# A four-column high part, value products and value multiplies moved ahead in each block, and the end of the first expert tiles in another order

## The chip, the cores and the metric

One core of a Trainium2 chip runs the kernel. The metric is the device time of one execution in microseconds (us), as the median of the runs. Engines are named as the profile names them: PE (TensorE, its matmuls) and PEld (its weight loads), DVE (VectorE), ACT (ScalarE), POOL (GpSimd), SP (SyncE, here a DMA queue).

## The reference

Two layers on x of 2 x 1024 tokens of 128 features. Each layer normalizes x, then adds an attention and an expert network of the normalized x. What the change touches is the end of layer 0's experts and the attention of layer 1:

```python
# layer 0, experts: one expert of 8 for each token, hidden 512
h = gelu(einsum('td,edh->teh', xf, w1)); y = einsum('teh,ehd->ted', h, w2)
out = einsum('te,ted->td', one_hot(argmax(logits)), y)
...
x = x + L0_attn(xn) + L0_ffn(xn)
xn = layernorm(x)
# layer 1, attention: 16 heads of 8, two causal windows of 16 keys
A = einsum('bshd,bsjhd,bskhd->bshjk', Q, K_win, Kp_win) / sqrt(8)    # masked where a window begins before token 0
P = softmax(A over the 256 pairs (j, k))
Z = einsum('bshjk,bsjhd,bskhd->bshd', P, V_win, Vp_win)
out = layernorm(Z @ Wo.T + x) * gamma + beta
```

## The kernel before, in words

Every engine has an instruction stream of its own, written out by hand, and the streams meet at semaphores. The order of the work is that of the code; nothing is planned at build time.

**Layer 1's attention** runs over 128 blocks (BLOCKS), each of 16 tokens of one of the two sequences (b = n % 2); a pair p of blocks has the same 16 positions. For a block n:

- PE `masks(n)` (L1636) writes the mask into two banks of PSUM out of a ring of three pairs (SRING), once the exponential of block n-3 has freed them; `scores(n, 0)` and `scores(n, 1)` (L1648) add the scores.
- DVE `key_max(n)` (L2181) takes the maximum over one window, PE `turn_max(n)` (L1661) turns that maximum by a product with the identity into `ps[:, 6]`, and DVE `max_parts(n)` takes the rest of the maximum over 32 columns (L2192, result -M of 4 columns a row in PSUM) and makes bf16 parts of it: the rows of the low half need -M minus its high part, the others -M itself. L2196 writes the high part, for 4 x 32 columns, times a column that is 1 in the low rows and 0 elsewhere; L2197 subtracts it.
- PE `shift(n)` (L1669) adds the parts to the scores, ACT `window_exp(n)` (L1153) takes the exponential, PE `value_products(n)` (L1685, two halves of 8 matmul records) sums the probabilities times the values and the probabilities themselves into `ps[:, 7]`.
- DVE `times_values(n)` (L2210) multiplies the first half by the values, ACT `take_sums(n)` (L1162) copies the second. Both free bank 7, and `value_products(n + 1)` waits for `take_sums(n)`. POOL's `window_sums` (L830 to L835), `products` (L812) and `values_spread` (L820) are done for each pair.
- After every 16 blocks DVE's `quotients` takes a reciprocal and a product (L2218, L2219), at n = 30, 46, ..., 126 and once more behind the loop's last block.
- In pairs 2 to 17 POOL also issues one scattering DMA each (L651).

PE's iteration n is, before: masks(n), scores(n), shift(n-2), turn_max(n-1), value_products(n-3). DVE's is key_max(n), max_parts(n-1), times_values(n-3), quotients where due. ACT's is window_exp(n-1), one key copy (L1145), take_sums(n-2).

**Layer 0's experts** run over 24 tiles of 128 tokens (MTILES). In PE's step n stand the turning of tile n+1 (L1516), the hidden product of n (L1522) and the result product of n-1 (L1532). In DVE's step n stand the copy of the turned tile n+1 (L2075), the copy of the result n-1 (L2072), and then what `beside_m0(n)` has: parts added to x_tok in steps 0 to 15, and `add_results(c)` for the four tiles of chunk c in steps 19 and 20 (RESULTS_AT), each with its four L2092 statistics. Step 20 ends with `stats1(0)`, six small operations (L2099 to L2104) that give the variance of sequence 0. POOL stores each result by an indirect DMA (L680); behind the store of tile 21 it waits for that variance and computes the norm's scale (L693 to L695, the middle one a power), and stores tiles 22 and 23 after that. `norms1(0)` (L2128), which waits for the scale, stands behind DVE's whole tile loop; ACT norms the other half of the sequence. Then PE turns the normed rows (`turn_xn1`, L1569), and the projections of layer 1 follow (`values_and_gate`, L1588; `setup_product`, L1576), in the banks that the tiles have used. SP loads the results of chunks 2 and 3 once all 24 tiles are stored.

Of the kernel before, what the change touches and what calls it, by code (L numbers as in the profile page):

```python
# [28 lines left out]
BF16 = mybir.dt.bfloat16  # L29
I32 = mybir.dt.int32  # L30
ALU = mybir.AluOpType
# [3 lines left out]
P = 128  # L35
# [5 lines left out]
NCH = N // CH  # L41
# [45 lines left out]
PROJECT_FROM = 4  # L87
M0_BY_ACT = 16
FIRST_RUN_TILES = 15
RESULTS_AT = 19  # L90
NORM_TILES = (0, 0) + (1,) * 9 + (0, 0)
EW = HID + FT * D
EWB = EW + FT
# [27 lines left out]
def chain(ins, steps):  # L121

    ins.then_inc(steps.sem, 1)
    steps.n += 1
    steps.eng.wait_ge(steps.sem, steps.n)
# [58 lines left out]
def build(nc, ctx, a, out):  # L184
    def sb(name, shape, dt=F32):
        return ctx.enter_context(nc.sbuf_tensor(name, shape, dt))
# [150 lines left out]
    sum2, at = carve(at, [P, B * 2 * TB, 2])  # L337
    assert at <= ARENA
    cmax = sb("key_max", [P, 2, NG * TB])
    hi_of_low = sb("block_max_hi_of_low_rows", [P, 2, HG, WIN], BF16)  # L340
    mparts = sb("block_max_parts", [P, 2, HG, WIN], BF16)
    low_part = sb("low_part_rows", [P, 1])
    head_cols = sb("head_columns", [P, 2 * HG])
# [275 lines left out]
    def _(pool):  # L619
# [35 lines left out]
        def send_results(tag):  # L655

            if tag == "m1":
                pool.wait_ge(sem("b2_in"), 16)

            def add_b2(n):  # L660

                pool.wait_ge(sem("tile_ys_ready"), n + 1)
                pool.wait_ge(sem("b2_taken"), n - FIRST_TILE[tag] + 1)
                pool.tensor_tensor(ys[:, n % ER, :], ys[:, n % ER, :], b2_now[:, n % 2], ALU.add) \
                    .then_inc(sem("b2_added"), 1)

            def take_b2(n):

                e = pool.value_load(tile_expert[0:1, n:n + 1], min_val=0, max_val=E - 1)
                pool.tensor_copy(b2_now[:, n % 2], b2_rows[:, bass.ds(e * D, D)]).then_inc(sem("b2_taken"), 1)  # L670

            def send(turn, u):
                if tag == "m1":
                    add_b2(turn * XR + u)
                    if turn * XR + u + 1 < FIRST_TILE[tag] + MTILES:
                        take_b2(turn * XR + u + 1)
                    pool.wait_ge(sem("b2_added"), turn * XR + u - FIRST_TILE[tag] + 1)
                else:
                    pool.wait_ge(sem("tile_ys_ready"), turn * XR + (u + 1))
                pool.indirect_dma_start(  # L680
                    out=ys_d[tag][:, :],
                    out_offset=bass.IndirectOffsetOnAxis(ap=xs[:, u % XR, D:DI].bitcast(I32), axis=0),
                    in_=ys[:, u % ER, :], in_offset=None).then_inc(sem(f"tile_ys_stored{u % ER}"), 16)


            if tag == "m1":
                take_b2(FIRST_TILE[tag])
            for n in range(FIRST_TILE[tag], FIRST_TILE[tag] + MTILES):
                send(n // XR, n % XR)
                if n == MTILES - 3:  # L690
                    L = lnb[:, 0]
                    pool.wait_ge(sem("ln_var"), B + 2)
                    chain(pool.tensor_scalar(L[:, 3], L[:, 3], 1.0 / D, LN_EPS, ALU.mult, ALU.add), st)  # L693
                    chain(pool.tensor_tensor(L[:, 6], L[:, 3], minus_half[:, 0:MT], ALU.pow), st)
                    pool.tensor_tensor(L[:, 1], L[:, 0], L[:, 6], ALU.mult).then_inc(sem("ln_scale"), 1)  # L695
                if n == FIRST_TILE["m1"] + LOOP_FROM["m1"] - 2:
                    pool.wait_ge(sem("ln_var"), B + 2 + B)
                    chain(pool.tensor_scalar(col[:, 3, :], col[:, 3, :], 1.0 / D, LN_EPS, ALU.mult, ALU.add), st)
                    pool.tensor_tensor(col[:, 3, :], col[:, 3, :], minus_half[:], ALU.pow).then_inc(sem("ln_scale"), 1)
# [494 lines left out]
    def _(pe):  # L1194
# [399 lines left out]
        turn_xn1(1)  # L1594
        for k in range(VPB):
            values_and_gate(k)
        setup_product("Wkp", 0)
        setup_product("Wk", 0)
        setup_product("Wq", 0)
# [90 lines left out]
        for n in range(BLOCKS + 3):  # L1690
            if n < BLOCKS:
                masks(n)
                scores(n, 0)
                scores(n, 1)
            if 2 <= n <= BLOCKS + 1:
                shift(n - 2)
            if 1 <= n <= BLOCKS:
                turn_max(n - 1)
            if n >= 3:
                value_products(n - 3)  # L1700

        def project(n):

# [17 lines left out]
    def _(dve):  # L1721
# [363 lines left out]
        def add_results(c):  # L2085

            v = slice(4 * c, 4 * c + 4)
            dve.wait_ge(sem("parts_added"), NT)
            dve.wait_ge(sem(f"results_in{c}"), 16)
            chain(dve.tensor_tensor(x_tok[:, v, :], x_tok[:, v, :], tmp_tok[:, v, :], ALU.add), st)  # L2090
            for t in range(4 * c, 4 * c + 4):
                last = dve.bn_stats(stats[:, t, :], x_tok[:, t, :])  # L2092
            chain(last, st)
# [13 lines left out]
        def beside_m0(i):  # L2107

            if i < NT:
                add_part(i)  # L2110
            elif RESULTS_AT <= i < RESULTS_AT + QH:
                add_results(i - RESULTS_AT)
                if i == RESULTS_AT + QH - 1:
                    stats1(0)

        tile_copies(TileCopies(dve, "m0", times_one, ln2_affine), FIRST_TILE["m0"], 0, "m0", beside=beside_m0)

        def norms1(b):

            L = lnb[:, b]  # L2120
            if b == 0:
                dve.wait_ge(sem("ln_scale"), B + 2)
            else:
                dve.wait_ge(sem("ln_std"), B + 2)
                chain(dve.reciprocal(L[:, 6], L[:, 4]), st)
                dve.tensor_tensor(L[:, 1], L[:, 0], L[:, 6], ALU.mult).then_inc(sem("ln_scale"), 1)
            for t in range(MT // 2):
                last = dve.tensor_scalar(xn_tok[:, b * MT + t, :], x_tok[:, b * MT + t, :], L[:, 0, t:t + 1],  # L2128
                                         L[:, 6, t:t + 1], ALU.add, ALU.mult)
            last.then_inc(sem("xn1_ready"), 1)  # L2130

        def setup_dve(name, c):

# [12 lines left out]
                            ps[:, full, 0:rest * (D + E)].rearrange("p (t d) -> p t d", d=D + E)[:, :, D:D + E]) \  # L2146
                .then_inc(sem("logits_taken"), 1)

        norms1(0)
        take_logits(0)  # L2150
        add_results(2)
        add_results(3)
        stats1(1)
        setup_dve("Wkp", 1)
        setup_dve("Wk", 1)
# [29 lines left out]
        def max_parts(n):  # L2185

            dve.wait_ge(sem("win_max_in_psum"), n + 1)
            if n >= 2:
# [4 lines left out]
                .then_inc(sem("win_nmax"), 1)  # L2193
            dve.wait_ge(sem("win_nmax"), n + 1)
            spread_nM = nM.unsqueeze(2).broadcast_to([P, HG, WIN])
            chain(dve.tensor_scalar(hi_of_low[:, two], spread_nM, low_part[:], None, ALU.mult), st)  # L2196
            dve.tensor_tensor(mparts[:, two], spread_nM, hi_of_low[:, two], ALU.subtract) \  # L2197
                .then_inc(sem("win_mparts"), 1)

        dve.wait_ge(sem("setup_by_act"), setup_count(len(SETUP) - 1, "A"))  # L2200
# [21 lines left out]
        for n in range(BLOCKS + QLAG + 1):  # L2222
            if n < BLOCKS:
                key_max(n)
            if 1 <= n <= BLOCKS:
                max_parts(n - 1)
            if 3 <= n < BLOCKS + 3:
                times_values(n - 3)
            if n >= QLAG + CHUNK and (n - QLAG) % CHUNK == 0:
                quotients((n - QLAG) // CHUNK - 1)  # L2230
        chain(dve.tensor_tensor(x_tok[:], x_tok[:], row(rows["L1_attn_beta"][:]), ALU.add), st)
# [84 lines left out]
```

## Time and profile before

| | |
|---|---|
| median of 3 runs | 988.48 us (986.4 to 992.54) |
| profiled execution, its own time | 990.46 us |
| its span, first to last instruction | 988.7 us |
| mean granted clock of TensorE over the span | 0.946 of full |
| PE busy | 899.5 us (91%) |
| DVE busy | 809.3 us (82%) |
| ACT busy | 616.8 us (62%) |
| POOL busy | 454.8 us (46%) |
| first expert tiles' last steps | about 497 to 510 us from the span's start |
| layer 1's attention blocks | about 547 to 912 us |

The span plus 1.76 us around it is the execution's own time. Busy shares are averages over stages with different limits, so the stages are read one by one: by the chain of work that ended last, by the instructions in order of time, and by who waited for whom.

### The profile page before, as it was taken

Reading aid. Unit: us, or ns where it says so; the run is one execution under the profiler, and the core shown is the slowest. Engines: PE = TensorE matmul, PEld = TensorE weight load, DVE = VectorE, ACT = ScalarE, POOL = GpSimd, SP = SyncE. Lnnn points to the kernel's source line nnn. Section 1 sums busy time; section 2 is a strip of 40 time slices with the busy share of each in tenths; the row PEclk is TensorE's granted clock in tenths of the full one; section 3 lists DMA queues with packets and bytes.
Section 4 is the critical chain, followed back from the end, with each engine's and each line's share of the span. In section 5 each row is a group of like instructions: output and inputs, shape, how many; then the busy total and the mean of one; then the engine's idle time right before and its main releaser. Section 6 shows DMA issues by size and latency. Waiting matters only on the chain.

```text
span 988.7 us, 21855 instructions
## 1 busy us (share of the span) xinstructions
PE 899.5 (91%) x7985; PEld 451.9 (46%) x7985; DVE 809.3 (82%) x1733; ACT 616.8 (62%) x936; POOL 454.8 (46%) x722
## 2 busy tenths in 40 slices
PE   4879999999999999987987899999999999997983
PEld 2312222222222223477974455555555555553973
DVE  6588999999999997474735888899899998996576
ACT  7656777777777777631355566565666656564941
POOL 3033000100001002343541499997878778786594
PEclk9578999999999999976998999999999999998997
DMA  3334821020212000152227111100000000001113
GB/s 89 100 90 115 144 80 53 23 73 6 70 33 75 2 2 3 38 162 55 65 77 221 34 36 35 36 29 27 25 26 27 24 27 24 27 19 34 39 41 104
DMA packets 71148, 54.12 MB, mean 55 GB/s; under 512 B 8931, under 2 KB 65235, under 8 KB 71043
## 3 DMA queue, kind: packets, MB, share of 16 engines
q1 hardware_dynamic: 67971, 47.25, 17.7%
q0 software_dynamic: 3072, 5.48, 1.8%
q8 instruction: 65, 1.06, 0.4%
q14 instruction: 40, 0.33, 0.1%
HBM read 38.73 MB, written 13.69 MB: 53 GB/s over the span
## 4 chain that ended last, share of the span: by engine, by line
PE 67%; DVE 11%; POOL 10%; issue 6%; ACT 3%; DMA 1%; POOLq 1%; SPq 1%; DVEq 0%; ACTq 0%
PE ps L1320 13%; PE ps L1303 11%; PE ps L1685 9%; PE ps L1270 8%; PE ps L1648 8%; PE ps L1661 3%; PE ps L1636 3%; DVE mx_halves L1846 2%; PE ps L1669 2%; PE ps L1522 2%; PE ps L1532 2%; POOL arena L830 1%; DVE z_and_den L2218 1%; POOL arena L812 1%; DVE key_max L2181 1%
## 5 line engine op out<-in xcount | busy, mean ns | idle before, releaser
L1846 DVE TENSOR_REDUCE mx_halves<-ps 128x1 f32<-128x512 f32 x512 | 328.6, 686 | 24.1 <-PE ps L1270 20.7
L1027 ACT ACTIVATE arena<-ps 128x1024 f32<-128x1024 f32 x256 | 248.1, 1021 | 96.0 <-PE ps L1303 96.0
L2181 DVE TENSOR_REDUCE key_max<-ps 128x64 f32<-128x1024 f32 x128 | 156.5, 1224 | 26.1 <-PE ps L1648 18.6
L1320 PE MATMUL ps<-arena 128*32 128x512 f32 x1024 | 137.2, 608 | 0.0
L1153 ACT ACTIVATE arena<-ps 128x1024 f32<-128x1024 f32 x128 | 131.1, 1024 | 9.7 <-PE ps L1669 7.8
L1303 PE MATMUL ps<-arena 123*128 123x512 bf16 x512 | 135.3, 387 | 0.1
L1648 PE MATMUL ps<-arena 64*128 64x256 f32 x1024 | 132.0, 377 | 1.1 <-POOL arena L812 1.0
L1162 ACT ACTIVATE xnT_and_red<-ps 128x256 f32<-128x256 f32 x128 | 49.2, 384 | 130.5 <-DVE xnT_and_red L2210 130.5
L731 POOL CAST max_parts<-neg_max 128x16 bf16<-128x16 f32 x16 | 3.1, 193 | 268.5 <-DVE neg_max L1835 268.5
L1270 PE MATMUL ps<-arena 48*128 48x512 bf16 x512 | 103.0, 403 | 12.8 <-DVE mx_halves L1846 10.8
L1648 PEld LDWEIGHTS ps<-arena 64*128 64x128 f32 x1024 | 97.7, 187 | 10.2 <-ACT arena L1145 2.4
L1270 PEld LDWEIGHTS ps<-arena 48*128 48x128 bf16 x512 | 24.6, 93 | 168.6 <-DVE mx_halves L1846 154.7
L830 POOL TENSOR_TENSOR arena<-xnT_and_red 128x512 f32<-128x512 f32 x64 | 81.3, 1270 | 6.8 <-ACT xnT_and_red L1162 6.8
L1685 PE MATMUL ps<-arena 128*32 128x256 f32 x1024 | 81.1, 387 | 2.3 <-ACT xnT_and_red L1162 1.8
L1685 PE MATMUL ps<-arena,quad_rows 128*32 128x256 f32 x1024 | 81.4, 383 | 0.0
L812 POOL TENSOR_TENSOR arena<-arena 128x512 f32<-128x512 f32 x64 | 69.3, 1083 | 9.1 <-DVE arena L2136 9.1
L820 POOL TENSOR_TENSOR arena<-arena,quad_rows 128x256 f32<-128x256 f32 x64 | 46.7, 729 | 51.6 <-PE ps L1685 46.6
L680 POOL DMA_INDIRECT m_results<-arena x48 | 50.3, 1047 | 39.8 <-DVE arena L2072 34.2
L1303 PEld LDWEIGHTS ps<-arena 123*128 123x128 bf16 x512 | 40.5, 99 | 61.3 <-ACT arena L1027 23.0
L1145 ACT ACTIVATE arena<-arena,head_columns 128x256 f32<-128x256 f32 x128 | 63.0, 499 | 0.1
L1522 PE MATMUL ps<-arena 128*128 128x128 f32 x384 | 55.6, 290 | 5.4 <-DVE arena L2072 4.5
L1669 PE MATMUL ps<-spread_max,block_max_parts 64*128 64x512 bf16 x256 | 49.0, 378 | 11.4 <-DVE block_max_parts L2197 11.4
(322 smaller groups left out, 1323.9 us busy)
## 6 DMA issues: line engine op xcount, KB each, us to landing
arena<-v_padded SPq DMA_DIRECT2D x128, 64.0 KB
arena<-in_L_ffn_w SPq DMA_DIRECT2D x2, 2048.0 KB, 9.0
arena<-in_L_ffn_w SPq DMA_DIRECT2D x16, 256.0 KB, 6.7
m_tokens_sorted<-xnT_and_red SPq DMA_DIRECT2D x2, 1548.0 KB, 16.2
arena<-m_tokens_sorted SPq DMA_DIRECT2D x48, 64.5 KB, 1.9
arena<-q_parts SPq DMA_DIRECT2D x32, 96.0 KB
arena<-q_parts SPq DMA_DIRECT2D x80, 32.0 KB
arena<-k_parts SPq DMA_DIRECT2D x24, 96.0 KB
```

The source lines that it names most:

```text
L812: pool.tensor_tensor(qk[:, p % PRING], q.unsqueeze(3).broadcast_to([P, B, TB, W]), kw, ALU.mult) \
L830: chain(pool.tensor_tensor(sum8, of[:, :, 0:8], of[:, :, 8:16], ALU.add), st)
L1027: act.activation(probs[:, k % 2, 2 * pair:2 * pair + 2, :], ps[:, 2 * pair:2 * pair + 2, :], ACT.Exp, scale=SCALE) \
L1153: act.activation(wprobs[:, n % 2].rearrange("p g s j -> p (g s j)"), ps[:, 2 * (n % SRING):2 * (n % SRING) + 2, :].rearrange("p a n -> p ( ...
L1270: pe.matmul(ps[:, ring_bank(r + half), :], Qs[side, slot, (qh * HG + h) * CH + q * P:(qh * HG + h) * CH + (q + 1) * P], keys[side, slot, a ...
L1303: mm = pe.matmul(ps[:, SC + h, :], Ks[0:SK, slot, h * T + m * P:h * T + (m + 1) * P], Qs[0:SK, slot, (qh * HG + h) * CH:(qh * HG + h + 1) ...
L1320: mm = pe.matmul(ps[32 * h:32 * h + 32, YB, :], Vg[:, G % RING, m, h, :], probs[:, n % 2, h, :], start=m == 0, stop=m == MT - 1)
L1522: m = pe.matmul(ps[:, 1 + u % ER, f * P:(f + 1) * P], wcur[:, u % ER, f * P:(f + 1) * P], xsT[:, u % ER, :], start=True, stop=True)
L1648: mm = pe.matmul(ps[:, 2 * (n % SRING) + x, g2 * TB * W:(g2 + 1) * TB * W], kdiag[side, c % 2, i, g2 * HG * WIN:(g2 + 1) * HG * WIN], qk[s ...
L1685: mm = pe.matmul(ps[32 * g:32 * g + 32, SUMS, part * TB * W:(part + 1) * TB * W], lhs, wprobs[:, n % 2, g].rearrange("p s j -> p (s j)"), ...
L1846: dve.tensor_reduce(mxh[:, X % 2, i % 2, i // 2:i // 2 + 1], ps[:, ring_bank(r), :], AX, ALU.max, negate=True).then_inc(sem("ring_taken"), 1)
L2181: dve.tensor_reduce(cmax[:, n % 2].rearrange("p (g s) -> p g s", s=TB), ps[:, t:t + 2, :].rearrange("p a (g s j) -> p (a g) s j", s=TB, j= ...
```

## The change

Four edits:

1. `hi_of_low` has 4 columns a row instead of 4 x 32. L2196 writes 4 values, and L2197 reads them broadcast.
2. PE's iteration n of the blocks is masks, scores, shift(n-2), value_products(n-3), turn_max(n-1).
3. DVE's iteration n is key_max(n), times_values(n-3), max_parts(n-1), quotients where due.
4. At the end of the first expert tiles: RESULTS_AT is 18, the addition and the statistics of a chunk stand in steps of their own (additions in 18 and 20, statistics in 19 and 21, stats1(0) in 21), `norms1(0)` stands in step 22, before the last two results are copied; POOL computes the scale behind the store of tile 20; and PE waits for the copies of all 24 results before it writes the first `setup_product`.

```diff
-RESULTS_AT = 19
+RESULTS_AT = 18
...
-    hi_of_low = sb("block_max_hi_of_low_rows", [P, 2, HG, WIN], BF16)
+    hi_of_low = sb("block_max_hi_of_low_rows", [P, 2, HG], BF16)
...
-                if n == MTILES - 3:
+                if n == MTILES - 4:
                     L = lnb[:, 0]
                     pool.wait_ge(sem("ln_var"), B + 2)
...
             values_and_gate(k)
+        pe.wait_ge(sem("tile_ys_ready"), FIRST_TILE["m0"] + MTILES)
         setup_product("Wkp", 0)
...
                 shift(n - 2)
+            if n >= 3:
+                value_products(n - 3)
             if 1 <= n <= BLOCKS:
                 turn_max(n - 1)
-            if n >= 3:
-                value_products(n - 3)
...
             chain(dve.tensor_tensor(x_tok[:, v, :], x_tok[:, v, :], tmp_tok[:, v, :], ALU.add), st)
+
+        def results_stats(c):
+
             for t in range(4 * c, 4 * c + 4):
                 last = dve.bn_stats(stats[:, t, :], x_tok[:, t, :])
             chain(last, st)
...
-            elif RESULTS_AT <= i < RESULTS_AT + QH:
-                add_results(i - RESULTS_AT)
-                if i == RESULTS_AT + QH - 1:
+            elif RESULTS_AT <= i < RESULTS_AT + 2 * QH:
+                c, by = divmod(i - RESULTS_AT, 2)
+                if by == 0:
+                    add_results(c)
+                else:
+                    results_stats(c)
+                if i == RESULTS_AT + 2 * QH - 1:
                     stats1(0)
-
-        tile_copies(TileCopies(dve, "m0", times_one, ln2_affine), FIRST_TILE["m0"], 0, "m0", beside=beside_m0)
+            elif i == RESULTS_AT + 2 * QH:
+                norms1(0)
...
-        norms1(0)
         take_logits(0)
-        add_results(2)
-        add_results(3)
+        for c in range(QH, NCH):
+            add_results(c)
+            results_stats(c)
...
-            chain(dve.tensor_scalar(hi_of_low[:, two], spread_nM, low_part[:], None, ALU.mult), st)
-            dve.tensor_tensor(mparts[:, two], spread_nM, hi_of_low[:, two], ALU.subtract) \
+            chain(dve.tensor_scalar(hi_of_low[:, two], nM, low_part[:], None, ALU.mult), st)
+            dve.tensor_tensor(mparts[:, two], spread_nM,
+                              hi_of_low[:, two].unsqueeze(2).broadcast_to([P, HG, WIN]), ALU.subtract) \
                 .then_inc(sem("win_mparts"), 1)
...
                 key_max(n)
+            if 3 <= n < BLOCKS + 3:
+                times_values(n - 3)
             if 1 <= n <= BLOCKS:
                 max_parts(n - 1)
-            if 3 <= n < BLOCKS + 3:
-                times_values(n - 3)
```

## Rows read from the trace of the kernel before

**Rows 1.** The page, part 4: the chain that ended last, by engine.

```profile
PE 67%; DVE 11%; POOL 10%; issue 6%; ACT 3%; DMA 1%; POOLq 1%; SPq 1%; DVEq 0%; ACTq 0%
```

**Rows 2.** The chain, 699 to 712 us: start, length (us), what.

```profile
700.77 0.86 PE ps L1685 x16
...
703.39 0.96 PE ps L1685 x16
```

**Rows 3.** Timeline of one block: start, length (us), instruction, [idle before].

```profile
701.79 1.03 PE L1648 MATMUL ps<-arena 64*128 64x256 f32 x8
...
702.65 0.38 PE L1669 MATMUL ps<-spread_max,block_max_parts 64*128 64x512 bf16 x2
...
702.75 0.38 ACT L1162 ACTIVATE xnT_and_red<-ps 128x256 f32<-128x256 f32 x1 [0.88 <-DVE xnT_and_red L2210]
702.87 1.23 DVE L2181 TENSOR_REDUCE key_max<-ps 128x64 f32<-128x1024 f32 x1
...
702.96 0.43 PE L1661 MATMUL ps<-ident,key_max 128*32 128x128 f32 x8
...
703.25 0.19 PEld L1685 LDWEIGHTS ps<-arena 128*32 128x32 f32 x8
703.28 0.64 PE L1685 MATMUL ps<-arena 128*32 128x256 f32 x8
...
704.01 0.29 DVE L2192 TENSOR_REDUCE ps<-ps 128x4 f32<-128x128 f32 x1
...
704.28 0.39 PE L1636 MATMUL ps<-mask_toks,mask_keys 64*128 64x512 bf16 x2
...
704.33 0.35 DVE L2196 TENSOR_SCALAR block_max_hi_of_low_rows<-ps,low_part_rows 128x128 bf16<-128x128 f32 x1
...
704.51 1.03 PE L1648 MATMUL ps<-arena 64*128 64x256 f32 x8
...
704.72 0.29 DVE L2197 TENSOR_TENSOR block_max_parts<-ps,block_max_hi_of_low_rows 128x128 bf16<-128x128 f32 x1
704.93 0.41 DVE L2210 TENSOR_TENSOR xnT_and_red<-ps,arena 128x256 f32<-128x256 f32 x1
```

**Rows 4.** Timeline where a reciprocal stands between two blocks.

```profile
720.96 0.41 DVE L2210 TENSOR_TENSOR xnT_and_red<-ps,arena 128x256 f32<-128x256 f32 x1
...
721.29 1.74 DVE L2218 RECIPROCAL z_and_den<-z_and_den 128x256 f32<-128x256 f32 x1
...
723.45 1.21 DVE L2181 TENSOR_REDUCE key_max<-ps 128x64 f32<-128x1024 f32 x1
...
725.29 0.29 DVE L2197 TENSOR_TENSOR block_max_parts<-ps,block_max_hi_of_low_rows 128x128 bf16<-128x128 f32 x1
...
725.63 0.10 PEld L1669 LDWEIGHTS ps<-spread_max,block_max_parts 64*128 64x128 bf16 x2 [1.85 <-DVE block_max_parts L2197]
```

**Rows 5.** Timeline: the reciprocal of four such stretches later.

```profile
899.55 1.74 DVE L2218 RECIPROCAL z_and_den<-z_and_den 128x256 f32<-128x256 f32 x1
```

**Rows 6.** Timeline: POOL's scattering DMAs of two pairs that follow each other.

```profile
605.07 1.01 POOL L651 DMA_INDIRECT m_tokens_sorted<-tmp_tok,m_slot  x1 [0.15 <-issue]
...
610.91 1.01 POOL L651 DMA_INDIRECT m_tokens_sorted<-tmp_tok,m_slot  x1 [0.15 <-issue]
```

**Rows 7.** Groups by line and shape, DVE: busy us, mean ns of one.

```profile
L2196 DVE TENSOR_SCALAR block_max_hi_of_low_rows<-ps,low_part_rows 128x128 bf16<-128x128 f32 x128 | 44.9, 351 | 4.5
...
L1965 DVE TENSOR_SCALAR run_places<-run_places 128x8 f32<-128x8 f32 x1 | 0.2, 231 | 0.0
```

**Rows 8.** Timeline of the end of the first expert tiles.

```profile
505.27 0.97 POOL L680 DMA_INDIRECT m_results<-arena  x1 [1.71 <-DVE arena L2072]
...
508.70 0.21 POOL L693 TENSOR_SCALAR first_norm_columns<-first_norm_columns 128x8 f32<-128x8 f32 x1
...
512.35 1.06 PE L1569 MATMUL ps<-ident,xn_tok 128*128 128x128 f32 x8 [2.27 <-DVE xn_tok L2128]
...
512.48 0.98 POOL L680 DMA_INDIRECT m_results<-arena  x1 [0.30 <-issue]
```

More of the change, by code:

```diff
@@ L2130, in norms1 @@
             last.then_inc(sem("xn1_ready"), 1)
+        tile_copies(TileCopies(dve, "m0", times_one, ln2_affine), FIRST_TILE["m0"], 0, "m0", beside=beside_m0)
         def setup_dve(name, c):
```

## The prediction, made before the changed kernel ran

> **What bounds the kernel now.** I read the chain that ended last first: two thirds of it is PE [rows 1], so a change off PE counts only where PE waits for it. Then I read the stage of the blocks in order of time. For some 30 blocks POOL sets the pace: its scattering DMAs of neighbouring pairs stand 5.84 us apart with no gap worth a wait, 2.92 us a block [rows 6]. Nothing in the change takes work from POOL, so a block loop below 2.92 us gives nothing there. From the end of the scattering (about 632 us) to the last blocks (about 904 us) a block takes alternately 2.62 and 2.72 us: in the chain the value products begin 2.62 us apart (700.77, 703.39), and they last 0.86 once and 0.96 once [rows 2]. Every 16 blocks a reciprocal on DVE is added: from the one at 721.29 to the one at 899.55 it is 64 blocks and 178.26 us, 44.57 us for 16 [rows 4, 5].
>
> Why 2.67 on average? There is a loop through two blocks [rows 3]. key_max starts at 702.87, times_values 2.06 later (704.93) since the four operations of the maximum stand between them; it lasts 0.41, ACT takes over after an estimated 0.03 and copies the sums in 0.38; the value products' weight load follows 0.12 after that (702.75 + 0.38 to 703.25), their matmul 0.03 later; the next masks 1.00 later (703.28 to 704.28), the scores 0.23 later (704.51), the key_max behind them 1.08 after their start (701.79 to 702.87). The sum is 5.34 us for two blocks, 2.67 for one. The second bound lies just under it: PE's own instructions, back to back, which are the 2.62 us of the short blocks. So at most 0.05 us a block can go before PE is full.
>
> **Part 1: the four-column high part.** L2196 writes 128 elements a row in 0.351 us [rows 7] and L2197 starts 0.39 after it [rows 3]. With 4 elements it will take about what another tensor-scalar with a column operand takes on 8 elements, 0.231 [rows 7]; with 4 elements fewer (0.22) and the same hand-over of 0.04 (704.68 to 704.72) I take 0.26 from start to start, a gain of 0.13. Bounds: 0.17 (0.1 below the row that is nearest, which no row here supports) and 0.39 (not shorter at all). L2197 reads its second operand broadcast; I leave it at its 0.29 and allow 0.03 more.
>
> By the Trainium skill's page "VectorE: DVE Perf Modes", section on the errata of SBUF sources, an operation from PSUM to SBUF costs 120 cycles plus its elements at 0.96 GHz; an estimate from that page is 0.13 us for 4 elements, 0.17 with the hand-over. For the old 128 elements it makes 0.26 where the row shows 0.351, so the trace does not agree, and its rule would make the sum that of rival A below.
>
> **Parts 2 and 3: the two new orders.** They break the loop above: times_values no longer stands behind the maximum, and the sums are ready long before the value products. But they make a loop of their own, through one block. Counted from the start S of the shift's matmul (702.65) [rows 3, 4]:
> - the value products follow where turn_max did, 0.31 later (702.65 to 702.96), with 0.03 from load to matmul: S + 0.34;
> - their last result is there 1.06 later: two halves 0.43 apart (half of 0.86, rows 2), of which one lasts 0.64: S + 1.41;
> - DVE starts times_values about 0.05 later (scores end at 702.82, key_max starts at 702.87): S + 1.46. It is free by then: key_max starts at S + 0.22 and lets the next one start 1.14 later (702.87 to 704.01), S + 1.36;
> - max_parts starts 0.33 after times_values (720.96 to 721.29). turn_max begins at S + 1.20 and takes 0.43, so it does not decide: S + 1.79;
> - L2192 to L2196 0.32, L2196 to L2197 0.26, L2197 0.29: S + 2.66;
> - PE's weight load 0.05 later (725.58 to 725.63), the matmul at once: S + 2.715.
>
> So the new loop is **2.715 us** a block against 2.67: the waits that go are replaced by one in which PE's value products, DVE's multiply, and the whole maximum stand in a row. PE's own sum stays 2.62, since shift to 32-column products and those to the masks are still the two changes of shape in a block. ACT is not late: the exponential needs the shift only, and the sums are ready well ahead of the value products.
>
> At a reciprocal, key_max starts 2.16 after it (721.29 to 723.45). New, the reciprocal starts 0.21 after L2197's start, at S + 2.58, key_max at S + 4.74, and mparts are ready 1.14 + 0.33 + 0.32 + 0.26 + 0.29 = 2.34 later; with 0.06 the second shift after S is at S + 7.14. Sixteen blocks then take 14 x 2.715 + 7.14 = 45.15 us against 44.57, +0.58; six such stretches lie between the reciprocals at n = 30 and n = 126: **+3.5 us**. Bounds: with L2196 at 0.17 the loop would be 2.625 and the stretch 43.8, -4.6 us in all; with 0.39, 2.845 and 47.1, +15. In POOL's part the loop of 2.715 is still below 2.92: nothing. In the last three blocks nothing more comes in, and the last value products no longer wait for two multiplies that stood behind a maximum: an estimated **-0.4** (0 to -1).
>
> **Part 4: the end of the first tiles.** POOL starts the norm's scale at 508.70, with the store of tile 21 ahead of it; the store of tile 20 began at 505.27 and took 0.97 [rows 8]. New the scale stands behind tile 20's store, so it could start at about 506.3, 2.4 us earlier. The variance is ready then: its statistics move one step back, but the steps before are lighter by as much, and PE, which in step 21 waited for a turned tile held up behind L2092, waits less. DVE's norms1 then holds back only the copies of the last two results, and no product of PE waits for these in the tiles. From L693 to PE's turning it is 3.65 us (508.70 to 512.35); 3.65 after 506.3 is near 510, about when PE is done with the last tile. PE's added wait has the first setup product behind it; it asks for a copy that DVE makes right after the norms, while PE turns eight tiles (1.06 us, rows 8) and does 16 products of values_and_gate, so I cost it at nothing; uncovered it would be a copy or two, under 1 us. In POOL's queue the stores of tiles 21 to 23 now stand behind the scale's three operations; the last one (512.48) waits for a copy that stands behind norms1, and I expect it 1.2 us earlier, half of the 2.4, an estimate. SP's loads of chunks 2 and 3 hang on that store, and the second sequence's additions and norms on these. So the attention's start moves by between 1.2 and 2.4: **-1.7 us** (-0.5 to -2.8).
>
> **Sum.** 3.5 - 0.4 - 1.7 = +1.4 us on the profiled 990.46, so 991.9. That execution was 1.98 above the median of the runs; on the median it makes 989.9.
>
> **Rivals.** A, PE becomes the bound, faster: if the small L2196 is as short as 0.17 or two of DVE's or PE's starts overlap more than in the rows, the loop falls under 2.63 and PE's sum holds. -4.6 - 0.4 - 1.7 = -6.7, 981.8 us. For it: the loop I add up is 0.09 over it, and is made of ten hand-overs. Against: each of them is a row's.
> B, the high part stays dear, slower: L2196 is bound by its column operand and its start, not its elements, and L2197's broadcast costs more. At 0.39 the loop is 2.845, and the time 988.48 + 15 - 2.1 = 1001.4 us. It decides from a loop of 2.80: 14 x 0.12 + 0.25 a stretch, about +12 for six, is what passes 1% with the 2.1 gained. Against it: the 0.231 for 8 elements.
> C, part 4 does not do what it says: the results' loads hold the chain where the norms did, or DVE's wait in norms1 delays the last tiles. No gain, 988.48 + 3.5 - 0.4 = 991.6 us.
>
> **How the numbers follow.** Forecast 0.58, A 0.22, B 0.08, C 0.12. The range goes down to A and up until half of what lies between the forecast and B is in: 981.5 to 997.0; the forecast's own is 986 to 994. A difference under 1% (9.9 us) is about what these runs can't tell from none. Faster by over 1% needs more than PE's bound leaves: 0.04. Slower by over 1% is most of B: 0.07. The rest, 0.89, is no change.
>
> **What the changed profile would show.** L2196 with 4 elements at 0.20 to 0.24 us. In the blocks behind the scattering, shift to shift an even 2.7 us instead of 2.62 and 2.72 in turn, and PE's load for the shift waiting for L2197 by about 0.1 in every block; if that wait is absent, A. Between reciprocals 45.1 us. ACT's sums no longer right before the value products' load. The pairs with scattering unchanged at 5.84. POOL's L693 near 506.3 and PE's first turning near 510. The prediction is wrong if times_values starts before S + 1.4, or if L2192 starts later than S + 1.9, behind turn_max.

## The result, and the profile after

| | before | after |
|---|---|---|
| median | 987.45 us (19 runs, 986.4 to 992.54) | 993.03 us (19 runs, 990.59 to 995.75) |
| ratio of the runs | | 1.0047 (95% interval 1.0036 to 1.0058) |
| profiled execution, its time | 990.46 us | 992.19 us |
| its span | 988.7 us | 990.4 us |

The kernel is slower by 0.5%, about 4.6 us by the ratio of the runs (3.6 to 5.7 by its interval; the two medians lie 5.6 apart): more than its measurement is uncertain, and less than the 1% of the forecast's "no change". Forecast was +1.4 us.

The blocks of the changed kernel, in order of time, as in [rows 3]: start, length (us), instruction, [idle before]. Line numbers have moved: L1670 is the shift, L1686 the value products, L1662 turn_max, L2221 times_values, L2202, L2206 and L2207 the maximum, its high part and the subtraction.

```profile
701.63 0.39 PE L1670 MATMUL ps<-spread_max,block_max_parts 64*128 64x512 bf16 x2
701.75 1.22 DVE L2191 TENSOR_REDUCE key_max<-ps 128x64 f32<-128x1024 f32 x1 [0.18 <-PE ps L1649]
701.95 0.16 PEld L1686 LDWEIGHTS ps<-arena 128*32 128x32 f32 x8 [0.23 <-issue]
701.95 0.64 PE L1686 MATMUL ps<-arena 128*32 128x256 f32 x8
...
702.40 0.61 PE L1686 MATMUL ps<-arena,quad_rows 128*32 128x256 f32 x8
...
702.84 0.40 PE L1662 MATMUL ps<-ident,key_max 128*32 128x128 f32 x8
...
703.09 0.42 DVE L2221 TENSOR_TENSOR xnT_and_red<-ps,arena 128x256 f32<-128x256 f32 x1
...
703.43 0.29 DVE L2202 TENSOR_REDUCE ps<-ps 128x4 f32<-128x128 f32 x1
703.54 0.39 ACT L1162 ACTIVATE xnT_and_red<-ps 128x256 f32<-128x256 f32 x1
...
703.75 0.22 DVE L2206 TENSOR_SCALAR block_max_hi_of_low_rows<-ps,low_part_rows 128x4 bf16<-128x4 f32 x1
...
704.01 0.29 DVE L2207 TENSOR_TENSOR block_max_parts<-ps,block_max_hi_of_low_rows 128x128 bf16<-128x128 f32 x1
704.35 0.10 PEld L1670 LDWEIGHTS ps<-spread_max,block_max_parts 64*128 64x128 bf16 x2 [0.33 <-DVE block_max_parts L2207]
704.36 0.39 PE L1670 MATMUL ps<-spread_max,block_max_parts 64*128 64x512 bf16 x2
```

From shift to shift it is 2.73 us (701.63 to 704.36), in every block between the reciprocals. The loop can be followed row by row: value products 0.32 behind the shift, times_values at +1.46, the maximum at +1.80, the high part at +2.12, the subtraction at +2.38, which ends 0.05 before the load of the next shift. That load now waits for DVE in each block. The waits of the stretch from 650 to 850 us say so too: who waited, for whom, us in total, times, longest.

```profile
ACT arena L1153 <- PE ps L1670: 60.9, 71, 0.9
...
PEld ps L1670 <- DVE block_max_parts L2207: 31.1, 71, 2.2
```

Before, it was `ACT xnT_and_red L1162 <- DVE xnT_and_red L2210`, the sums waiting for the multiply, with 70.8 us, and the load of the shift waited four times in the stretch, at the reciprocals.

Around a reciprocal, as [rows 4]:

```profile
717.86 1.74 DVE L2229 RECIPROCAL z_and_den<-z_and_den 128x256 f32<-128x256 f32 x1
...
719.63 0.67 DVE L2230 TENSOR_TENSOR z_and_den<-z_and_den 128x256 f32<-128x256 f32 x1
...
720.23 1.21 DVE L2191 TENSOR_REDUCE key_max<-ps 128x64 f32<-128x1024 f32 x1
721.36 0.41 DVE L2221 TENSOR_TENSOR xnT_and_red<-ps,arena 128x256 f32<-128x256 f32 x1
...
722.26 0.29 DVE L2207 TENSOR_TENSOR block_max_parts<-ps,block_max_hi_of_low_rows 128x128 bf16<-128x128 f32 x1
...
722.61 0.10 PEld L1670 LDWEIGHTS ps<-spread_max,block_max_parts 64*128 64x128 bf16 x2 [2.22 <-DVE block_max_parts L2207]
```

The reciprocals at n = 30 and 126 start at 626.81 and 899.99 us, against 631.98 and 899.55 [rows 5] before: 273.18 us for six stretches, 45.53 each, against 267.57 and 44.6.

**The blocks beside POOL's scattering DMAs.** The prediction had POOL set the pace here for some 30 blocks, 2.92 us each. The shifts say something else. Before, they follow each other by 2.62 and 2.72 us in turn up to 608.86, as in the later blocks; POOL goes at its own pace, and only in the last eight blocks of the stage have the others caught up with it. From there a pair takes 5.84 us, and PE's scores wait for POOL's products:

```profile
611.84 0.41 PE L1669 MATMUL ps<-spread_max,block_max_parts 64*128 64x512 bf16 x2
...
614.49 0.38 PE L1669 MATMUL ps<-spread_max,block_max_parts 64*128 64x512 bf16 x2
...
616.74 1.13 PE L1648 MATMUL ps<-arena 64*128 64x256 f32 x8 [0.24 <-POOL arena L812]
...
617.68 0.41 PE L1669 MATMUL ps<-spread_max,block_max_parts 64*128 64x512 bf16 x2
```

In the changed kernel the shifts stand 2.73 us apart from the second one (550.38) to the one at 621.29, and only one block, of 2.91 us, is longer. From the first key_max to the reciprocal at n = 30 both kernels take much the same, 82.56 and 82.30 us, some 2.74 us a block. With the high part alone, below, the blocks go at 2.62 and wait longer at the end, and it is 82.08. So POOL bounds when this stage ends, not its pace, and a loop of 2.73 is just fast enough to meet it.

**The end of the first tiles.** POOL's stores and the start of the scale, to be laid beside [rows 8]:

```profile
502.30 0.96 POOL L680 DMA_INDIRECT m_results<-arena  x1 [0.95 <-DVE arena L2073]
503.75 0.20 POOL L693 TENSOR_SCALAR first_norm_columns<-first_norm_columns 128x8 f32<-128x8 f32 x1 [0.48 <-DVE first_norm_columns L2108]
506.15 1.07 POOL L680 DMA_INDIRECT m_results<-arena  x1 [0.16 <-issue]
507.65 0.98 POOL L680 DMA_INDIRECT m_results<-arena  x1 [0.44 <-DVE arena L2073]
508.94 0.97 POOL L680 DMA_INDIRECT m_results<-arena  x1 [0.30 <-issue]
```

PE, then the addition of chunk 2 and the first key_max on DVE:

```profile
507.38 1.06 PE L1569 MATMUL ps<-ident,xn_tok 128*128 128x128 f32 x8 [0.35 <-DVE xn_tok L2136]
...
509.19 2.12 PE L1588 MATMUL ps<-w_Wv_and_gate,xnT_and_red 128*128 128x136 f32 x16 [0.74 <-ACT xnT_and_red L1096]
...
514.32 0.69 DVE L2091 TENSOR_TENSOR x_tok<-x_tok,tmp_tok 128x512 f32<-128x512 f32 x1 [2.27 <-DMA tmp_tok<-m_results]
...
544.51 2.35 DVE L2191 TENSOR_REDUCE key_max<-ps 128x64 f32<-128x1024 f32 x2
```

Before, the copy of the logits stands right ahead of the same addition, and the addition waits for nothing else:

```profile
518.39 0.21 DVE L2143 COPY route<-ps 128x48 f32<-128x48 f32 x1 [6.19 <-ACT z_and_den L1116]
...
518.59 0.68 DVE L2090 TENSOR_TENSOR x_tok<-x_tok,tmp_tok 128x512 f32<-128x512 f32 x1
```

The scale starts 4.9 us earlier than before, but two traces may not be compared by their absolute times here. Tile 18's hidden product, with nothing changed ahead of it, starts at 493.55 against 495.57 before, 2.02 us earlier already. Tile 20's starts at 497.64 against 499.65, 2.01 earlier: the one changed operation ahead of it, the addition of chunk 0 in step 18, does not move it. It is the mark used here. Nor are the 2.0 us the work of the change: in the kernels with the old end of the tiles, below, tile 20's hidden product starts anywhere from 497.06 to 499.98. So each stage has to be measured from a mark of its own.

| stage, from to | before | after | difference |
|---|---|---|---|
| start, to tile 20's hidden product | 499.65 | 497.64 | -2.01, not the change |
| to the addition of chunk 2 | 18.94 | 16.68 | -2.26, part 4 |
| to the first key_max | 30.83 | 30.19 | -0.64, not the change (30.21 with the high part alone) |
| to the reciprocal at n = 30 (POOL's part) | 82.56 | 82.30 | -0.26 |
| six stretches | 267.57 | 273.18 | +5.61, parts 1 to 3 |
| to the end of the span | 89.15 | 90.41 | +1.26 |
| span | 988.7 | 990.4 | +1.7 |

Without the 2.0 us ahead of the change the sum is +3.7, near the +4.6 of the runs.

### The profile page after: what moved, and what is told of

Same layout as the page of the kernel before. It is cut to its first block, busy times and chain, and to the rows that moved or that the text cites. A ratio compares the mean times of both kernels' runs of the same rounds, so it can differ in the third digit from the quotient of the medians.

```text
span 990.4 us, 21858 instructions
## 1 busy us (share of the span) xinstructions
PE 899.0 (91%) x7985; PEld 455.1 (46%) x7985; DVE 803.9 (81%) x1733; ACT 621.3 (63%) x936; POOL 455.1 (46%) x722
## 4 chain that ended last, share of the span: by engine, by line
PE 74%; DVE 11%; issue 5%; POOL 4%; ACT 2%; DMA 1%; POOLq 1%; SPq 1%; DVEq 0%; ACTq 0%
PE ps L1320 13%; PE ps L1686 12%; PE ps L1303 11%; PE ps L1649 10%; PE ps L1270 8%; PE ps L1670 4%; PE ps L1637 4%; PE ps L1662 2%; PE ps L1522 2%; DVE mx_halves L1847 2%; PE ps L1532 2%; DVE z_and_den L2229 1%; POOL m_results L680 1%; POOL arena L664 1%; DVE key_max L2191 1%
## 5 line engine op out<-in xcount | busy, mean ns | idle before, releaser
L1686 PE MATMUL ps<-arena 128*32 128x256 f32 x1024 | 82.7, 395 | 1.1 <-ACT xnT_and_red L1162 1.1
L1686 PE MATMUL ps<-arena,quad_rows 128*32 128x256 f32 x1024 | 79.7, 383 | 0.0
L2221 DVE TENSOR_TENSOR xnT_and_red<-ps,arena 128x256 f32<-128x256 f32 x128 | 54.2, 424 | 21.8 <-PE ps L1686 9.0
L1162 ACT ACTIVATE xnT_and_red<-ps 128x256 f32<-128x256 f32 x128 | 49.2, 385 | 29.1 <-DVE xnT_and_red L2221 22.0
L1670 PE MATMUL ps<-spread_max,block_max_parts 64*128 64x512 bf16 x256 | 50.1, 388 | 14.5 <-DVE block_max_parts L2207 14.5
```

Source lines behind the costliest of these rows:

```text
L1670: mm = pe.matmul(ps[:, 2 * (n % SRING) + x, :], mparts[side, n % 2].rearrange("p j c -> p (j c)"), spread[side].rearrange("p r j -> p (r j)"),
L1686: mm = pe.matmul(ps[32 * g:32 * g + 32, SUMS, part * TB * W:(part + 1) * TB * W], lhs, wprobs[:, n % 2, g].rearrange("p s j -> p (s j)"), ...
```

## The experiments

All ratios are to the kernel before, run on the same chip beside them.

**The high part alone.** Both old orders and the old tiles.

```diff
-            chain(dve.tensor_scalar(hi_of_low[:, two], spread_nM, low_part[:], None, ALU.mult), st)
...
+            chain(dve.tensor_scalar(hi_of_low[:, two], nM, low_part[:], None, ALU.mult), st)
...
```

> The kernel before with the four-column high part alone, both old orders kept. Loop theory (the block period is set by a chain of waits): the old loop through two blocks loses 0.13 us, 5.34 to 5.21, 2.605 a block, which is under PE's own 2.62, so every block takes 2.62 us instead of 2.62 and 2.72 in turn, and 16 blocks with a reciprocal take 43.6 to 43.8 us instead of 44.57. Total: 5 to 6 us faster, ratio about 0.994. Rival (the block period is PE's issue and changes of shape, DVE has slack): no change, 44.5 us a stretch. Rival (the broadcast read makes L2197 dear): 44.6 or more.

Measured: 981.77 us (11 runs; before 988.95), ratio 0.9935 (0.9917 to 0.9954), 6.4 us. Its blocks:

```profile
751.18 0.29 DVE L2197 TENSOR_TENSOR block_max_parts<-ps,block_max_hi_of_low_rows 128x128 bf16<-128x128 f32 x1
...
751.65 0.10 PEld L1669 LDWEIGHTS ps<-spread_max,block_max_parts 64*128 64x128 bf16 x2
...
751.87 0.38 PE L1669 MATMUL ps<-spread_max,block_max_parts 64*128 64x512 bf16 x2
...
754.27 0.10 PEld L1669 LDWEIGHTS ps<-spread_max,block_max_parts 64*128 64x128 bf16 x2
...
754.49 0.38 PE L1669 MATMUL ps<-spread_max,block_max_parts 64*128 64x512 bf16 x2
```

2.62 us in every block (751.87, 754.49), and the parts are ready 0.18 us before the load needs them. The six stretches take 262.66 us, 4.9 less than before, 0.05 a block. The loop through two blocks was what bound, and PE is the next. Both rivals fall.

**The two orders alone.** The high part keeps its 128 columns.

```diff
+            if n >= 3:
+                value_products(n - 3)
             if 1 <= n <= BLOCKS:
                 turn_max(n - 1)
-            if n >= 3:
-                value_products(n - 3)
...
+            if 3 <= n < BLOCKS + 3:
+                times_values(n - 3)
             if 1 <= n <= BLOCKS:
                 max_parts(n - 1)
-            if 3 <= n < BLOCKS + 3:
-                times_values(n - 3)
```

> The kernel before with the two new orders alone, the high part still 128 columns. Loop theory: the one-block loop of value products, multiply, maximum and parts is 2.73 (as in the changed kernel) + 0.13 = 2.86 us a block, 47.6 us a stretch of 16, so about 18 us slower than before in the six stretches between the reciprocals at n = 30 and 126, 19 or so in all, ratio about 1.019. Rival (the extra time of the changed kernel is PE's, in the step from the shift to the products of 32 columns): the period stays at 2.73, 45.5 us a stretch, about 6 us slower in all.

Measured: 1010.77 us (6 runs; before 988.95), ratio 1.0225 (1.0197 to 1.0252), 22 us slower.

```profile
752.28 0.10 PEld L1669 LDWEIGHTS ps<-spread_max,block_max_parts 64*128 64x128 bf16 x2 [0.46 <-DVE block_max_parts L2197]
...
753.74 0.42 DVE L2210 TENSOR_TENSOR xnT_and_red<-ps,arena 128x256 f32<-128x256 f32 x1 [0.25 <-PE ps L1685]
...
755.14 0.10 PEld L1669 LDWEIGHTS ps<-spread_max,block_max_parts 64*128 64x128 bf16 x2 [0.46 <-DVE block_max_parts L2197]
```

2.86 us a block, to the hundredth what the loop gives, and 285.02 us for the six stretches, +17.5. So 0.13 us of DVE work off the loop is worth 0.13 a block with the new orders, and only 0.05 with the old ones, where PE comes in. Another 3.3 us went where 2.86 was expected to hide under POOL's 2.92: from the first key_max to the reciprocal at n = 30 it is 85.9 us against 82.56. The shifts of this stage stand 2.86 us apart from the second one on, and 28 blocks with 0.13 us more than in the changed kernel make 3.6, which is what 85.9 exceeds its 82.30 by. So POOL's 2.92 hid nothing. In this trace the part behind the reciprocal at n = 126 is 3.1 us longer than before, too.

**One order at a time**, each with the four-column high part.

```diff
+            if n >= 3:
+                value_products(n - 3)
             if 1 <= n <= BLOCKS:
                 turn_max(n - 1)
-            if n >= 3:
-                value_products(n - 3)
```

for PE's, and for DVE's:

```diff
+            if 3 <= n < BLOCKS + 3:
+                times_values(n - 3)
             if 1 <= n <= BLOCKS:
                 max_parts(n - 1)
-            if 3 <= n < BLOCKS + 3:
-                times_values(n - 3)
```

> Four-column high part, PE's new order (value products ahead of the turned maximum), DVE's old order (maximum ahead of times_values). Loop theory: a loop from value products to value products, through turn_max 0.89, its end 0.40 + 0.05, the maximum and parts 0.79, the multiply 0.42, ACT's sums 0.41, PE's load 0.15: 3.11 us a block, about 51 us a stretch of 16, and slower than POOL's 2.92 too, so about 45 us slower than before in all. Rival (each new order costs a small fixed time of its own, adding up to the 0.11 a block of the pair): 2.65 to 2.75 a block, within 8 us of before.

> Four-column high part, PE's old order, DVE's new order (times_values ahead of the maximum). Loop theory: from shift to shift, turn_max 0.31, value products 0.25 later, their end 1.07 + 0.05, multiply 0.34, maximum and parts 0.87, load 0.06: 2.95 us a block, about 49 us a stretch of 16, some 28 us slower than before. Rival (a small fixed time for each order): 2.65 to 2.75 a block, within 8 us of before.

Measured: PE's order 1039.02 us (2 runs; before 987.88), ratio 1.0508 (1.0476 to 1.054); DVE's order 1020.47 us (2 runs), ratio 1.032 (1.0289 to 1.0352). The value products of the first, with the wait that ends before each:

```profile
739.97 0.64 PE L1685 MATMUL ps<-arena 128*32 128x256 f32 x8 [0.43 <-ACT xnT_and_red L1162]
...
743.09 0.64 PE L1685 MATMUL ps<-arena 128*32 128x256 f32 x8 [0.43 <-ACT xnT_and_red L1162]
```

and the multiply of the second:

```profile
739.97 0.42 DVE L2211 TENSOR_TENSOR xnT_and_red<-ps,arena 128x256 f32<-128x256 f32 x1 [0.60 <-PE ps L1685]
...
742.91 0.42 DVE L2211 TENSOR_TENSOR xnT_and_red<-ps,arena 128x256 f32<-128x256 f32 x1 [0.55 <-PE ps L1685]
```

3.12 and 2.94 us a block, where 3.11 and 2.95 were worked out. An order has no price of its own: each makes another loop, and either alone is far worse than the pair. The totals were expected too low, 45 and 28 us where they are 50 and 32, mostly for the stage with POOL's DMAs again: to the reciprocal at n = 30 it is 93.0 and 88.2 us, 10.7 and 5.9 more than in the changed kernel, and 28 blocks with 0.39 and 0.215 us more make 10.9 and 6.0.

**Part 4 alone** (all of it, as in the diff of the change), **and the early scale alone**, which is one line:

```diff
-                if n == MTILES - 3:
+                if n == MTILES - 4:
```

> The kernel before with part 4 alone (the end of the first expert tiles). In the changed kernel the blocks started 4.9 us earlier than before, of which 2.1 were there at tile 21 already. Theory: part 4 is worth 2.8 us, ratio about 0.997, and from the hidden product of tile 23 to the first key_max it is that much shorter. Rival (it is worth what was predicted): 1.7 us. Rival (the start is luck of the clock): nothing, ratio 1.000.

> The kernel before with one line of part 4 alone: POOL computes the norm's scale behind the store of tile 20, all else stays, DVE's norms still behind the last copy. Theory (the gain is that both moves come together): the scale is ready near 508.5, DVE starts the norms when the last copy is done, about 510.4 instead of 510.98, so 0.5 us or less, ratio 0.9995, no measurable change. Rival (the early scale is what part 4 gives): L2128 starts 2.4 us earlier and the time falls as with the whole of part 4, ratio about 0.998.

Measured: part 4 alone 986.39 us (12 runs; before 988.95), ratio 0.9977 (0.9959 to 0.9995). The early scale alone 986.42 us (12 runs; before 987.88), ratio 0.9981 (0.9965 to 0.9996). The interval of the first, 0.5 to 4 us gained, holds the 2.8 of my theory and the 1.7 of its rival alike. My expectation for the second fell: one line gives most of it. From tile 20's hidden product to the addition of chunk 2, one trace each:

| kernel | us |
|---|---|
| before; high part alone | 18.94; 18.81 |
| orders alone: both; PE's; DVE's (old end of the tiles) | 19.14; 19.11; 18.15 |
| early scale alone; with the high part | 17.12; 17.10 |
| all of part 4: alone; changed kernel; orders undone, twice | 16.70; 16.68; 16.61, 16.72 |
| part 4 with norms1 behind the tile loop | 16.55 |

So against the kernel before the early scale is worth 1.8 of 2.25 us; against the kernel with DVE's order it would be 1.0 of 1.5, so these differences are good to about 1 us. I had looked at when DVE starts the norms (they start 3.22 us behind tile 23's hidden product instead of 3.87). But what the second sequence waits for is the last store and SP's load behind it, and the power stood ahead of the last two stores; with the scale one store earlier it runs beside tiles 22 and 23, and the last store comes 11.76 us behind tile 20's hidden product instead of 12.83. That is 1.1 us. The rest lies between that store and the addition, 5.36 us with the early scale and 6.11 before. Here the products that follow the turning seem to be the reason, before and with the early scale alone:

```profile
514.15 3.78 PE L1588 MATMUL ps<-w_Wv_and_gate,xnT_and_red 128*128 128x136 f32 x16 [0.74 <-ACT xnT_and_red L1096]
```

```profile
511.21 2.12 PE L1588 MATMUL ps<-w_Wv_and_gate,xnT_and_red 128*128 128x136 f32 x16 [0.74 <-ACT xnT_and_red L1096]
```

The same 16 products take 2.12 instead of 3.78 us. In the changed kernel, where they take 2.12 too, the granted clock from 510 to 515 us is 1.00; before it is 0.74 from 515 to 520 us, a mean of the levels 2.4 and 1.2 GHz. But the late scale does not make them slow, nor does their time decide. In three more kernels with the old end of the tiles (the orders alone: both, PE's, DVE's) PE stands idle ahead of the turning for 2.26 or 2.27 us, as in [rows 8], and the products take 2.12. This is the one with both orders:

```profile
514.54 2.12 PE L1588 MATMUL ps<-w_Wv_and_gate,xnT_and_red 128*128 128x136 f32 x16 [0.74 <-ACT xnT_and_red L1096]
...
519.12 0.69 DVE L2090 TENSOR_TENSOR x_tok<-x_tok,tmp_tok 128x512 f32<-128x512 f32 x1 [1.72 <-DMA tmp_tok<-m_results]
```

The addition then waits for SP's load instead of the logits and is no earlier: 6.25, 6.29 and 5.26 us behind the last store in the three. What makes the load take 5.3 us in most traces and 6.3 in two is open.

**Both orders undone**, twice, and with two shorter forms of part 4.

> The changed kernel with both new orders undone: four-column high part and part 4. Loop theory with part 4 at 2.8 us: 5.5 + 2.8 = 8 us faster than before, ratio about 0.992, and some 13 us faster than the changed kernel. If the orders are harmless (the loss lies elsewhere): within 2 us of the changed kernel.

> The kernel with both orders undone again (four-column high part and all of part 4), on the same chip as the two before: 0.9917 as measured, 980.5, so that the three can be told apart if they differ by more than 1 us. Stretch of 16 blocks 43.7 us, tile 20's hidden product to the addition of chunk 2 16.7 us.

> Old orders in the blocks, four-column high part, part 4 but with norms1(0) behind the whole tile loop again: the early scale and the lighter steps without the norms ahead of the last two copies. Theory (what sets the start of the second sequence is the last tile's store and the load behind it): the last store comes about 0.6 us earlier after tile 23's hidden product than with the norms ahead (4.3 instead of 4.9), the addition of chunk 2 as much, 0.5 us faster than with all of part 4; too little for the ratio, to be read in the trace. Rival (PE's early turning is what pays): about 1 us slower.

> The kernel before with the four-column high part and the early scale alone, seven changed lines. Theory: the two add up, 0.9935 times 0.998, ratio 0.991 to 0.992, 979.5 to 981; from tile 20's hidden product to the addition of chunk 2 17.1 us as with the early scale alone. Rival (the lighter steps and early norms are worth something that the single experiments hid): 1 us or more behind the kernel with all of part 4.

| kernel | us | ratio to before |
|---|---|---|
| orders undone (before 988.95) | 980.54, 6 runs | 0.9917 (0.9891 to 0.9943) |
| the same again (before 987.75) | 980.28, 6 runs | 0.9922 (0.9904 to 0.994) |
| norms1 behind the tile loop (987.75) | 980.42, 6 runs | 0.9927 (0.9905 to 0.9948) |
| high part and early scale alone (987.75) | 982.9, 6 runs | 0.9938 (0.9917 to 0.996) |

The kernel with both orders undone is the fastest: 0.8% under the kernel before, and some 12 us under the changed one. Its stretches take 43.72 us. Norms1 behind the tile loop cannot be told from it. With the early scale alone in place of part 4 it is 2.6 us more by the medians; that is past the 1 us of the rival, and short of the 979.5 to 981 expected, but the intervals overlap, and in the traces the end of the tiles accounts for 0.4 us only (17.10 against 16.72); 1.7 us stand ahead of tile 20 and 1.9 behind the reciprocal at n = 126. In the trace norms1 behind the loop gives 0.1 to 0.2 us, not 0.5: the last store comes 4.77 us behind tile 23's hidden product, against 4.90 in its neighbour, since POOL's three stores follow the scale back to back and leave nothing to gain from an earlier copy.

**The reciprocal in pieces**, on top of the orders undone.

```diff
-CHUNK = 16
+CHUNK = 4
```

> Old orders, four-column high part, part 4, and DVE's reciprocal and product in pieces of 4 blocks instead of 16. Theory: with a loop of 2.62 DVE has about 0.3 us free in a block, and the weight load of the shift is ready 0.2 ahead of need; a piece of 64 elements takes about 0.45 for the reciprocal and 0.25 for the product, 0.7 to 0.9 with the wait between, so a piece costs 0.2 to 0.4 us where a whole one costs 1.8: 4 pieces 0.8 to 1.6. Between nothing and 1 us gained a stretch of 16, 0 to 7 us in all, and about 1 us at the last quotients; ratio to before 0.984 to 0.991. Rival (DVE has no slack that a piece can use): as the kernel without the pieces or slower, 0.992 and over.

Measured: 986.75 us (12 runs; before 987.88), ratio 0.9986 (0.9971 to 1.0001), 6 us slower than without the pieces. The rival held.

```profile
740.22 0.54 DVE L2229 RECIPROCAL z_and_den<-z_and_den 128x64 f32<-128x64 f32 x1
...
740.37 0.38 PE L1670 MATMUL ps<-spread_max,block_max_parts 64*128 64x512 bf16 x2
...
740.80 0.69 DVE L2230 TENSOR_TENSOR z_and_den<-z_and_den 128x64 f32<-128x64 f32 x1
...
741.41 1.21 DVE L2191 TENSOR_REDUCE key_max<-ps 128x64 f32<-128x1024 f32 x1
...
743.47 0.39 PE L1670 MATMUL ps<-spread_max,block_max_parts 64*128 64x512 bf16 x2 [0.32 <-DVE block_max_parts L2207]
...
746.39 0.38 PE L1670 MATMUL ps<-spread_max,block_max_parts 64*128 64x512 bf16 x2
```

A piece holds key_max up for 1.19 us, and the next two shifts come after 3.10 and 2.92 us instead of 2.62: 0.78 us a piece, 3.1 for four, where a whole one costs 1.8. The second of these delays is the one I had left out: the late multiply makes the sums late (they start at 743.77, 0.30 us behind the shift, where one block earlier they start 0.03 ahead of it), and these the next value products (0.83 us behind their shift instead of 0.55).

## Why the prediction was right, and where its terms were off

- **What bounds the kernel.** Right from the end of the scattering on: the loop through two blocks at 2.67 and PE at 2.62 just under it; the high part alone made every block 2.62. Wrong ahead of it, where POOL was said to set the pace for some 30 blocks.
- **Part 1, L2206 at 0.22 us.** Right to the hundredth (0.222, start to start 0.26 in the changed kernel), read from a tensor-scalar of 8 elements with a column operand [rows 7]. The Trainium skill's page "VectorE: DVE Perf Modes", section on the errata, gave an estimate of 0.13; the measurement decides for 0.222.
- **Parts 2 and 3, the loop of 2.715.** Right in mechanism and nearly in size: 2.73. The terms differ by a hundredth or two each (the value products 0.32 behind the shift where I had 0.34, the maximum 0.34 behind times_values where I had 0.33). The weight load's wait for L2207 reads 0.33 us in each block where I had said about 0.1: the bracket counts all of that engine's idle time, and the block itself lost 0.11 against PE's 2.62.
- **The stretch with a reciprocal.** The direction was right, the term too small: 45.15 was worked out, 45.53 measured, +5.6 us for six stretches instead of +3.5. Some 0.2 is the loop, 14 times 0.015. The rest is at the reciprocal: key_max followed it by 2.37 us (717.86 to 720.23), not 2.16, because the product between them, 0.47 us at the reciprocal of [rows 4], took 0.67 here: 0.2 again, and the two make 45.15 into 45.5. Why it took longer is not known. The stretch's two bounds also counted a shorter or longer L2196 once in the 7.14 us around the reciprocal, where it stands twice: 0.1 us a stretch.
- **POOL's part, nothing.** Right in number (-0.26 us), for a wrong reason, and so by luck. The 2.92 was POOL's own pace and not that of the blocks. Before, the blocks ran ahead of it at 2.67 and waited at the end; the changed loop of 2.73 came out just as late. The prediction's rule that a loop below 2.92 gives nothing here fails at 2.86, which cost 3.6 us more than 2.73; loops of 2.94 and 3.12 cost 5.9 and 10.7 more, as if POOL had no part in it.
- **The last blocks, -0.4.** Wrong in sign: from the reciprocal at n = 126 to PE's first turned tile it is 12.83 us against 12.12. What had it wrong is the wait that was to go. Before, the last two value products wait 0.73 and 1.04 us for the sums of the block ahead of them; now the first of these waits is gone, the other stays (1.05, at 910.96), and the last shift, which had no wait before, waits 0.99 us for the parts. The granted clock comes on top. It was 0.57 from 905 to 910 us and 0.50 from 910 to 915, against 0.83 and 0.51 before. PE had stood idle for 2.82 us behind the reciprocal, before for 2.60. The two orders alone have the same: 2.89 us idle, a clock of 0.50 from 5 to 15 us behind the reciprocal, 13.84 us in all. With the high part alone it is 2.44 us idle, a clock of 1.00 from 5 to 10 us behind it, and 10.25 us, and the same within 0.01 us in the two kernels with both orders undone and the one with norms1 behind the tile loop. That speaks for the new orders as what tips the clock, but the kernels with the old orders vary too (10.25 to 12.12 us), and no run shows it by itself.
- **Part 4, -1.7.** Right in sign, 2.26 in this pair of traces, 1.5 to 2.5 against the others with the old end, and 2.3 in the runs of part 4 alone. The last store comes 11.30 us behind tile 20's hidden product against 12.83 (508.94, 512.48), 1.5 us earlier where I had 1.2. In the trace before, the addition of chunk 2 had the logits ahead of it, which the slow products held up; now it waits 2.27 us for SP's load, as it did without slow products in three kernels with the old end. The scale itself came 2.9 us earlier by the mark where I had 2.4.
- **Rivals.** A did not happen here; it is what the old orders with the new high part do. B and C did not happen.

So the sum of +1.4 was right in direction and too small, by 3.2 us against the runs. In the traces it is 2.3: 2.1 in the stretches and 1.7 behind them, less 0.6 in part 4, 0.6 ahead of the first key_max, which is not the change, and 0.3 beside POOL.

## What to carry to other kernels

Where engines hand a block to each other, write down each loop of waits with the number of blocks it goes through, and divide: an edit that breaks the longest one buys only the distance to the next, here 0.05 us a block. Swapping two independent steps is no free reordering; it makes a new loop, and here the block's time with DVE's order alone (2.94), PE's alone (3.12), both (2.73) and none (2.62 with the short high part) could each be worked out to 0.02 us from rows of traces that were at hand. An engine that repeats at an even pace does not set the pace of the others for that: look at their own spacing, since they may run ahead of it and wait only at the end. Compare stages between traces from marks that the change cannot reach, and look at the same stage in every kernel that shares its code before a difference between two of them is given a cause.

## What the runs showed of the hardware

- A tensor-scalar from PSUM of 4 elements a row with a column operand takes 0.222 us, one of 128 elements 0.351: 32 times the elements for 1.6 times the time.
- A reciprocal of 64 elements takes 0.54 us and one of 256 takes 1.74; the product behind it took 0.58 us on average with 64 elements, and 0.48 with 256 in the kernel before and 0.61 in the changed one, so it is not the elements alone that set it.
- Sixteen products of 128 x 136 (f32) took 2.12 us at a granted clock of 1.00 and 3.78 at the lower level (0.54 on average over them). With the old end of the tiles, after 2.26 or 2.27 us of idle PE and the turning, they were slow in two kernels (3.78 and 3.68) and fast in three, one trace each.
- From the last store of the results to the addition that waits for SP's load of them it took 5.3 to 5.4 us in most traces, and 6.25 and 6.29 in two.
